# Grouped experts with fetches by token, and the high halves of the masked scores read in place as a strided stationary operand

### What does this kernel compute?

```python
x = layernorm(x + attention(x))
x = layernorm(x + moe(x))

# attention, per sequence: 16 heads of 8
q, k = elu(q) + 1, elu(k) + 1
context = einsum('bhtd,bhtde->bhte', q, cumsum(einsum('bhtd,bhte->bhtde', k, v)))
out = context / (einsum('bhtd,bhtd->bht', q, cumsum(k)) + 1e-6)      # then @ w_out.T + b_out

# moe, per sequence of s = 256 tokens, K = 2, E = 8, capacity = 80
expert_weights = softmax(x @ gate_w.T)
selected = top_k(expert_weights, 2)
combined_mask = those of the chosen whose count within the expert is <= capacity
dispatch = einsum('bsm,bsec->ebcm', x, dispatch_mask)
h1 = einsum('ebcm,emh->ebch', dispatch, w1)
h3 = einsum('ebcm,emh->ebch', dispatch, w3)
expert_out = einsum('ebch,ehm->ebcm', silu(h1) * h3, w2)
final = einsum('ebcm,bsec->bsm', expert_out, combine_mask)           # mask times probability
```

### Which lines change?

The work after attention is regrouped: the sequences form four groups of eight, and for each group all experts run, one chunk of 640 slots each (32 chunks). All experts' weights stay in SBUF. A chunk's result goes unscaled to DRAM by one store. Once a group's eight chunks are stored, the tokens fetch their two rows each by indirect loads (four for a sequence), and VectorE combines them with the token's row by the probabilities, and normalizes; this is laced into the chunks of the following group, and for the last group comes at the end. The up products take two PSUM tiles of three banks in turn, the down products one of two banks. The slot numbers that went through a one-hot product and DRAM are now row numbers computed for each token.

The high part of the masked scores, and of the gated values in the experts, is no longer copied: TensorE and the subtraction read the upper 16 bits of each fp32 word in place, as a bf16 view with a step of two elements. The fp32 tile of the scores is held for both halves of a sequence.

```diff
+    G = 8
+    NG = B // G
+    GS = G * CAP
+    SUB = GS // P
+    NB = NG * E
+    NZ = 3
+    HC = CAP // 2
+    HALF = E * HC
...
+        am_hi = am[:, :, :, :, :].rearrange("p h r j t -> p (h r j t)").bitcast(bf16)\
+            .rearrange("p (h r j t o) -> p h r j t o", h=2, r=R, j=J, o=2)
...
+        g_hl = g32[:, :, :, :].rearrange("p q k s -> p (q k s)").bitcast(bf16)\
+            .rearrange("p (q k s o) -> p q k s o", q=2, k=FK, o=2)
...
+        up = [ctx.enter_context(nc.psum_tensor(f"up{i}", [P, 1536], fp32)) for i in range(2)]
+        down_ps = ctx.enter_context(nc.psum_tensor("down", [P, 1024], fp32))
...
+            def store_y(nb):
+                g, e = nb // E, nb % E
+                sp.wait_ge(eo_a, nb + 1)
+                r0 = 1 + e * GS
+                sp.dma_start(y_rows[g][r0:r0 + GS, :].rearrange("(s p) c -> p s c", p=P), eo[:, nb % 2, :, :])\
+                    .then_inc(y_stored[nb % 2], 16)
...
-                    pool.wait_ge(ya, n(b, YA, f"hi{h}{r}"))
+                    pool.wait_ge(yv, n(b, YV, f"am{h}{r}"))
...
-                    g.tensor_tensor(am_hl[:, 1, r, :, :], am32[:, r, :, :], am_hl[:, 0, r, :, :], ALU.subtract)\
+                    g.tensor_tensor(am_lo[:, r, :, :], am32[:, h, r, :, :], am_hi[:, h, r, :, :, 1], ALU.subtract)\
...
-                def prob_parts():
-
-                    pool.wait_ge(zv, n(bz, ZV, "pr"))
-                    if since(bz, 2):
-                        pool.wait_ge(dt, prev2(bz, DT, "i1"))
-                    pool.sem_inc(passed_p, 1)
-                    parts = aux[:, par, :, :]
-                    g.tensor_copy(parts[:, :, 0:E], pr[:, :, :]).then_inc(zp, 1)
-                    pool.wait_ge(zp, n(bz, ZP, "ph"))
-                    g.tensor_tensor(pres[:, :, :], pr[:, :, :], parts[:, :, 0:E], ALU.subtract).then_inc(zp, 1)
-                    pool.wait_ge(zp, n(bz, ZP, "r1"))
-                    pool.sem_inc(passed_p, 1)
-                    g.tensor_copy(parts[:, :, E:2 * E], pres[:, :, :]).then_inc(zp, 1)
-                    pool.wait_ge(zp, n(bz, ZP, "pm"))
-                    g.tensor_tensor(parts[:, :, 2 * E:3 * E], pres[:, :, :], parts[:, :, E:2 * E], ALU.subtract)\
...
-            def add_rows(nb, c, par, cpar):
-                pool.wait_ge(eo_v, nb + 1)
...
+            def gather(q):
+                gp = q // G
+                if q % G == 0:
+                    for stored in y_stored:
+                        pool.wait_ge(stored, (gp + 1) * E // 2 * 16)
+                if q >= 2:
+                    pool.wait_ge(cv, n(q - 2, CV, "z1"))
...
-                    g.indirect_dma_start(
-                        out=acc, out_offset=bass.IndirectOffsetOnAxis(
-                            ap=idx[:, par, c * SUB + s:c * SUB + s + 1], axis=0),
-                        in_=eo[:, cpar, s, :], in_offset=None, compute_op=ALU.add).then_inc(added[cpar], 16)
...
+                for k in range(K_TOP):
+                    for h in range(2):
+                        g.indirect_dma_start(
+                            out=yg[:, q % 2, k, h, :], out_offset=None, in_=y_rows[gp],
+                            in_offset=bass.IndirectOffsetOnAxis(ap=idx[:, q, k, h:h + 1], axis=0))\
+                            .then_inc(gathered[q % 2], 16)
...
+            gather(0)
+            for q in range(B):
+                if q + 1 < B:
+                    gather(q + 1)
+                rstd_c(q)
...
-                def slot_info(q):
-                    if isinstance(bd, int) and bd == 0:
...
-                    v.tensor_tensor(rows_out[:, 4 * q:4 * q + 4, :],
-                                    p_d[0:NAUX, 0:HALF].rearrange("p (e c) -> p e c", c=CAP),
-                                    aux_mask[0:NAUX, 4 * q:4 * q + 4, :], ALU.mult).then_inc(dv, 1)
...
+            def gate_chunk(nb):
+                p = nb % 2
                 for k in range(FK):
+                    u = nb * FK + k
+                    dve.wait_ge(silu_a, u + 1)
+                    if nb >= 2 and k == 0:
+                        dve.wait_ge(down_t, nb - 1)
...
+                    h3 = up[k % 2][:, GS:2 * GS] if k < 3 else up[1][0:FT, 0:GS]
+                    v.tensor_tensor(g32[0:rows, p, k, :], sil[0:rows, k % 2, :], h3, ALU.mult).then_inc(gate_v, 1)
...
+                        low_part(nb, k - 1)
+
+            def low_part(nb, k):
+                p, rows = nb % 2, P if k < 3 else FT
+                dve.wait_ge(gate_v, nb * FK + k + 1)
+                low = gl[:, p, k, :] if k < 3 else g_hl[FT:2 * FT, p, k, :, 1]
+                v.tensor_tensor(low, g32[0:rows, p, k, :], g_hl[0:rows, p, k, :, 1], ALU.subtract).then_inc(low_v, 1)
...
+            def combine(q):
+                p = q % 2
+                dve.wait_ge(gathered[p], (q // 2 + 1) * 4 * 16)
+                dve.wait_ge(x1_loaded[p], (q // 2 + 1) * 16)
+                if q >= NZ:
+                    dve.wait_ge(out_stored[q % NZ], q // NZ * 16)
+                for h in range(2):
+                    ins = v.scalar_tensor_tensor(out=zc[:, q % NZ, h, :], in0=yg[:, p, 0, h, :],
+                                                 scalar=prob[:, q, h, 0:1], in1=x1c[:, p, h, :],
+                                                 op0=ALU.mult, op1=ALU.add)
+                ins.then_inc(cv, 1)
...
+            for nb in range(NB):
+                q = nb - E - 1
+                if q >= 0:
+                    combine(q)
+                gate_chunk(nb)
+                if q >= 0:
+                    combine_second(q)
+                    statistics_c(q)
+                low_part(nb, FK - 1)
+                if q >= 0:
+                    variance_c(q)
+            for q in range(NB - E - 1, B):
+                combine(q)
+                combine_second(q)
+                statistics_c(q)
+                variance_c(q)
...
-                def scores_high(h, r):
-
-                    act.wait_ge(yv, n(b, YV, f"am{h}{r}"))
-                    if h:
-                        act.wait_ge(yt, n(b, YT, f"ctx0{r}"))
-                    elif since(b, 1):
-                        act.wait_ge(yt, prev(b, YT, f"ctx1{r}"))
-                    a.activation(am_hl[:, 0, r, :, :], am32[:, r, :, :], ACT.Copy).then_inc(ya, 1)
...
+            def evacuate(nb):
+                act.wait_ge(down_t, nb + 1)
+                if nb >= 2:
+                    act.wait_ge(y_stored[nb % 2], nb // 2 * 16)
+                a.activation(eo[:, nb % 2, :, :].rearrange("p s m -> p (s m)"), down_ps[:, 0:GS], ACT.Copy)\
+                    .then_inc(eo_a, 1)
...
-                        hi, lo = am_hl[:, 0, r, j, :], am_hl[:, 1, r, j, :]
+                        hi, lo = am_hi[:, h, r, j, :, 1], am_lo[:, r, j, :]
...
-                    m = NAUX if part == "i" else C
-                    src = {"i": aux, "h": x1h, "l": x1l}[part]
+                    src = {"h": x1h, "l": x1l}[part]
...
+            def up_half(nb, e, k, part):
+                g = nb // E
+                u = nb * FK + k
+                if u >= 2 and part == 0:
+                    pe.wait_ge(gate_v, u - 1)
+                w0 = (k + 3 * part) * P if k < 3 else 6 * P
+                lo, hi = part * GS, (part + 1) * GS
+                while lo < hi:
+                    end = min(hi, (lo // 512 + 1) * 512)
+                    o_ = up[k % 2][:, lo:end]
+                    s0 = g * GS + lo - part * GS
+                    xh_, xl_ = (xd[:, e, s0:s0 + end - lo] for xd in (xdh, xdl))
+                    t.matmul(o_, wh[:, e, w0:w0 + P], xh_, start=True, stop=False)
+                    t.matmul(o_, wh[:, e, w0:w0 + P], xl_, start=False, stop=False)
+                    ins = t.matmul(o_, wl[:, e, w0:w0 + P], xh_, start=False, stop=True)
+                    lo = end
+                return ins
...
+                        t.matmul(o_, g_hl[:, p, k, ss, 1], wh[:, e, w], start=(k == 0), stop=False)
+                        t.matmul(o_, g_hl[:, p, k, ss, 1], wl[:, e, w], start=False, stop=False)
+                        t.matmul(o_, gl[:, p, k, ss], wh[:, e, w], start=False, stop=False)
...
+            for nb in range(NB):
+                up_chunk(nb)
+                if nb:
+                    down_chunk(nb - 1)
+            down_chunk(NB - 1)
...
```

More of the change, by code:

```diff
@@ L204, in build @@
[L204 to L211, removed]
+        WC = 2 * F + FK * C
+        wst = sb("wst", [P, WC])
+        wh = sb("wh", [P, E, WC], bf16)
+        wl = sb("wl", [P, E, WC], bf16)
+        am32 = am
@@ L212, in build @@
+        crs = sb("crs", [P, 2, 2])
+        cnm = sb("cnm", [P, 2, 2])
+        cnmr = sb("cnmr", [P, 2, 2])
+        up = [ctx.enter_context(nc.psum_tensor(f"up{i}", [P, 1536], fp32)) for i in range(2)]
+        down_ps = ctx.enter_context(nc.psum_tensor("down", [P, 1024], fp32))
+        bank = [t[:, 512 * i:512 * (i + 1)] for t, k in ((up[0], 3), (up[1], 3), (down_ps, 2)) for i in range(k)]
         p_qkv = bank[0]
@@ L256, in build @@
         gate_v = sem("gate_v")
```

(147 more changed lines are left out.)

555 lines of the change are left out of this document (182 added, 373 removed).

### What does the profiler show before the change?

The page is one execution under the profiler, slowest core; times in us unless marked ns, Lnnn a source line. Parts: engine busy times, 40 slices in busy tenths (PEclk is TensorE's granted clock), DMA queues, the critical chain, the costliest instruction groups (busy, mean ns, idle before and its releaser), DMA issues. The chain is left out here.

```text
span 1075.7 us, 31881 instructions
## 1 busy us (share of the span) xinstructions
PE 888.2 (83%) x9024; PEld 571.0 (53%) x9064; DVE 827.1 (77%) x1993; ACT 660.3 (61%) x1506; POOL 832.6 (77%) x928
## 2 busy tenths in 40 slices
PE   4888898988989989899898967997989889898900
PEld 2656565665665656566566632554555546455500
DVE  4599888988898888988888964876868677685625
ACT  4667777777776777767777744554545445454408
POOL 6778788787887888878878752878787787888754
PEclk9997666666676676766767657999989899998955
DMA  0030000000000000000010001334343343423355
GB/s 28 22 99 19 23 27 16 21 26 21 27 16 21 27 21 27 16 21 27 16 32 16 24 13 39 56 31 60 31 63 56 34 58 30 59 26 33 31 117 220
DMA packets 66892, 41.55 MB, mean 39 GB/s; under 512 B 14666, under 2 KB 64588, under 8 KB 66844
## 3 DMA queue, kind: packets, MB, share of 16 engines
q0 software_dynamic: 23040, 10.50, 10.7%
q1 hardware_dynamic: 43804, 30.46, 9.4%
HBM read 19.68 MB, written 21.25 MB: 38 GB/s over the span
## 5 line engine op out<-in xcount | busy, mean ns | idle before, releaser
L619 POOL DMA_INDIRECT acc<-eo,idx x160 | 266.8, 1667 | 82.0 <-issue 67.7
L547 POOL TENSOR_TENSOR am<-am 128x512 bf16<-128x512 f32 x192 | 247.1, 1306 | 74.9 <-ACT am L1131 71.7
L728 DVE TENSOR_TENSOR am<-bank,tri 128x512 f32<-128x512 f32 x256 | 171.3, 681 | 36.2 <-PE bank L1358 33.6
L1220 ACT ACTIVATE sil<-bank 128x512 f32<-128x512 f32 (+1 forms) x160 | 95.2, 595 | 124.0 <-PE bank L1508 118.6
L1131 ACT ACTIVATE am<-am 128x512 bf16<-128x512 f32 x256 | 157.5, 623 | 18.0 <-DVE am L728 15.9
L949 DVE TENSOR_TENSOR am<-sil,bank 128x512 f32<-128x512 f32 (+1 forms) x160 | 108.4, 683 | 41.9 <-ACT sil L1220 41.1
L1358 PE MATMUL bank<-qkT 32*128 32x128 bf16 x1024 | 132.1, 291 | 2.6 <-DVE am L728 1.6
L1212 ACT ACTIVATE gh<-am 128x512 bf16<-128x512 f32 (+1 forms) x160 | 99.7, 623 | 50.0 <-DVE am L949 49.2
L1507 PE MATMUL bank<-xdl,wh 128*128 (+1 forms) x280 | 107.9, 385 | 10.9 <-issue 5.9
L1506 PE MATMUL bank<-xdh,wh 128*128 (+1 forms) x240 | 92.3, 384 | 24.2 <-DVE am L949 24.1
L1376 PE MATMUL bank<-vh,am 128*128 128x9 bf16 x1024 | 101.9, 171 | 7.8 <-DVE s L746 3.6
(11 more groups left out here) (164 smaller groups left out, 2292.2 us busy)
## 6 DMA issues: line engine op xcount, KB each, us to landing
wst<-w SPq DMA_DIRECT2D x24, 192.0 KB
xT<-x_t SPq DMA_DIRECT2D x32, 128.0 KB, 2.1
x<-x SPq DMA_DIRECT2D x32, 128.0 KB, 2.1
acc<-x SPq DMA_DIRECT2D x32, 128.0 KB, 1.8
xdh<-acc SPq DMA_DIRECT2D x8, 512.0 KB, 4.1
out<-xdh SPq DMA_DIRECT2D x8, 512.0 KB, 2.8
acc<-eo,idx POOLq DMA_INDIRECT x160, 3.3
acc<-zrow SPq DMA_DIRECT2D x1, 1280.0 KB, 6.9
```

The costliest lines, as they stand in the source:

```text
L547: g.tensor_tensor(am_hl[:, 1, r, :, :], am32[:, r, :, :], am_hl[:, 0, r, :, :], ALU.subtract)\
L619: g.indirect_dma_start(out=acc, out_offset=bass.IndirectOffsetOnAxis(ap=idx[:, par, c * SUB + s:c * SUB + s + 1], axis=0), in_=eo[:, cpar, ...
L728: v.tensor_tensor(am32[:, r, :, :], p_sc[r % 2][:, :].rearrange("p (j t) -> p j t", j=J), m, ALU.mult).then_inc(yv, 1)
```

### How fast was the old version?

| | before |
|---|---|
| median of three runs | 1083.65 us (1081.9 to 1085.42) |
| span of the profiled execution | 1075.7 us |
| TensorE matmul busy | 888.2 us (83%) |
| VectorE busy | 827.1 us (77%) |
| GpSimd busy | 832.6 us (77%) |
| ScalarE busy | 660.3 us (61%) |

### What did the forecast say?

Attention was taken as bound by its score-to-context chain, the experts by GpSimd's adding transfers. From 1083.65 us, 55 us gained in attention and 26 in experts and tail gave about 1003 us, range 945 to 1060.

### Faster or slower?

The edit cost 2.0% of the run time.

The kernel is slower: 1104.34 us (1103.02 to 1104.43 over four runs) against 1082.78 us, a ratio of 1.0199 with a 95% interval of 1.0159 to 1.0239. The profiled span is 1101.3 us, 25.6 us more than before.

What follows compares the result with a forecast made beforehand.

Steps and rivals of the forecast that it cites:

- Attention is held by the chain scores, mask, high copy, low part, context: Attention: no engine is full; ScalarE's high copy delays GpSimd's low parts, ahead of which GpSimd idles 74.9 of 130 us.
- 55 us are gained in attention: Attention: removing the copy hop, a buffer wait and small work gains 55 us; TensorE's busy share caps it near 75.
- TensorE's clock: Attention: the share of full speed granted to TensorE, given as 0.68 in the profile before the change.
- The experts and the tail take 405 us instead of 431: From attention's end, put at about 645 us, to the kernel's end: 405 us instead of 431, so 26 us gained.
- 32 chunks, with the start: Experts: VectorE leads at about 9.7 us a chunk, 7.4 for gates and low parts plus combining; 32 chunks take 310 us.
- three boundaries: Experts: at three group boundaries the combine waits in order for a store and four gathers, about 8 us each.
- tail: After the last chunk: 32 gathers at 1.97 us, 63 us, and about 8 us more to the last store.
- The tail's 32 gathers cost what the old transfers did: Tail: each gather takes the old adding transfer's time and gap, 1.97 us, so 32 take 63 us.
- GpSimd's adding transfers are the limit of the experts before: Experts before the change: GpSimd limits, with 160 adding transfers taking 266.8 us busy plus 82.0 us idle.
- The strongest way to the other side, slow strided loads: Strided stationary operand: 3,328 loads at twice 103 ns add up to 343 us; if 40% shows, the kernel ends near 1140 us.

### Why was the prediction wrong?

It said 1003 us (945 to 1060), 81 us faster; the kernel took 1104.34 us, 2% slower. The main cause is order, not work: operations that the change put into the engines' in-order queues stand ahead of operations on which the next step depends. In attention there are two, a copy of a dispatch product on ScalarE behind an exponential that waits for TensorE, and the row numbers on VectorE ahead of the second feature operation (the elu of queries and keys). With both moved out of the way and nothing removed the kernel took 1057.3 us, 47 us less, and was 2.2% faster than before. In the experts it is the combining, which VectorE takes up before the next gates although the group's first gather has not begun; there it idles 11.01, 8.95 and 9.10 us at the three steps from one group to the next. With the combining one chunk later the kernel took 1071.75 us, 32.6 us less. The two moves in attention, or the later combining by itself, turn the loss into a gain. All three together were not run. (These kernels were timed later than the change; by their ratios to the kernel before, timed beside each, the gains are 45 and 31 us.)

Step by step, where a slot is one sequence's turn of the pipeline in attention:

- *Attention is held by the chain scores, mask, high copy, low part, context.* Wrong. It was read from GpSimd's 74.9 us of idle time behind ScalarE's copies. That idle time was worth little on the loop that sets the slot. With the scores read in place in the kernel before, so that the copies go and the scores are held for both halves, it took 1065.63 us, only 1.1% less (slot 18.92 to 18.46 us, attention 15 us shorter), and GpSimd idled 52.5 us behind VectorE instead. TensorE still waited up to 1.9 us in a slot for the low part of the stacked features, which the copies do not feed.
- *So 55 us are gained in attention, out of the 75 that TensorE's idle time allows.* This is the step that failed most: attention lost 18.1 us. The sum counted what goes and put no price on the places of what comes. The copy behind the exponential made TensorE wait 0.98 us in the middle of a slot, and the row numbers delayed the features by 0.6 us, and by 2.0 us once the other wait was gone. Moved alone they gave back 10 and 17 us, together 47. Even then attention ended at 630.3 us instead of 657.0 before, a gain of 27 us: even with the new operations out of the way the 55 were about twice too large.
- *TensorE's clock* was taken as it stood, at 0.68; with the wait in the middle of the slot it was granted 0.54. The first theory, that the lower clock costs clearly more than the wait itself, did not hold. In the kernel before, with such a wait of 0.98 us put in, the clock fell to 0.54 too, and the slot grew by 1.1 us. In the changed kernel, with the row numbers already moved, taking the wait away raised the clock from 0.53 to 0.64 and saved 0.95 us a slot. But what the clock alone costs is not shown. In the middle of the stage TensorE's products took 0.9 us less per slot in the second case and 1.6 us more in the first, while its idle time changed by 0.1 and 0.4 us, both downwards. Wait and clock came and went together.
- *The experts and the tail take 405 us instead of 431.* They took 426.2 instead of 418.7. The base was too long, since attention was said to end at 645 us, by GpSimd's last operation, while TensorE and ScalarE still made dispatch products until 657.0. The terms, where a boundary is the step from one group's last chunk to the next group's first:

| term | forecast us | measured us |
|---|---|---|
| 32 chunks, with the start | 310 | 24.3 + 338.6 - 31.4 = 331.5 |
| three boundaries | 24 | 20.50 + 21.02 + 19.90 - 3 x 10.02 = 31.4 |
| tail | 71 | 63.2 |

  (24.3 us from the last dispatch copy to the first result, 338.6 us from there to the last.) A chunk costs 10.02 us, near the 9.7 of the forecast, but by luck: between boundaries the distance is nearly the same without combining (10.02 to 10.40 in the first group) and with it. From 880 to 960 us TensorE is busy 74.81 of 80 us at a clock of 1.00 and VectorE 61.16, or 7.7 us a chunk, so TensorE leads, not VectorE. The start was not in the sum. The boundary was seen, and sized at 8 instead of 10.5 us.
- *The tail's 32 gathers cost what the old transfers did, 1.97 us with the gap.* Too much: an adding transfer took GpSimd 1.67 us and a fetch 1.03, and with gaps and the operations of the norm between them the tail's fetches took 50.9 us instead of 63. The copy and store of the last result ahead of them, 4 us, were not in the sum.
- *GpSimd's adding transfers are the limit of the experts before.* Not tested by a run. From 800 to 880 us GpSimd was busy 64.40 of 80 us and TensorE 70.57. Four transfers, with what stands between them, took 9.1 us for a chunk of 512 slots (160 of them between 674.9 and 1036.3 us); between boundaries 512 slots now take 8.0 us.
- *The strongest way to the other side, slow strided loads,* did not happen: context products follow each other at 0.02 to 0.03 us with packed and with strided weights. The kernel ended on the other side by a way that was partly named (the boundaries) and partly not (the order in attention). The Trainium skill ("TensorE: Matmul & The Clock Gate", section "Weight-path perf modes — Fast Weight Load (FWL) and DoubleRow") says that the fast weight load reads four chunks of 32 columns, packed or strided, and that it is on for 128 weights of a type other than FP32. The trace agrees, for a step of two bf16 elements: 0.02 to 0.03 us from product to product in both kernels.

### What carries over to other kernels?

When a change takes work off an engine and puts other work on one, the price of the new work is set by its place in the queue: for each inserted operation, ask what it waits for, and which operation behind it is on the loop. Idle time that ends with a certain releaser is worth its length only if the engine that idles is itself what the next step waits for: here 74.9 us of it, removed at its cause, shortened attention by 15 us. Two such waits can hide each other, so that either mend alone shows little (10 and 17 us here, and 47 together): after a mend, look where the wait went before dropping the theory. And when a wait and the clock change together, compare the busy and the idle time of a slot before saying which of the two was paid.

### What did the runs show of the hardware?

- Reading the upper half of fp32 words in place as the stationary operand, a step of two bf16 elements, cost TensorE nothing that the spacing of the products shows (0.02 to 0.03 us), and the kernel before with this alone, which saves ScalarE's copies, was 1.1% faster.
- A wait of about 1 us put into the middle of a slot of 19 us brought the granted clock from 0.68 to 0.54 in the kernel before, although TensorE was idle less in all (12.6 of 130 us instead of 15.3): its idle time was split differently, not longer. In the changed kernel, which has such a wait, the clock was 0.54 too, and taking the wait away brought it to 0.63. What the clock itself cost was not measured apart from the wait.
- VectorE's small product of two SBUF tiles (128 x 32) took 0.19 us when it began after GpSimd's subtractions, and 0.98 us when it lay beside one. With the scores read in place in the kernel before, the larger subtraction on VectorE (128 x 512) took 1.53 us when GpSimd's had begun 0.07 us ahead of it, and 0.68 us when it began 0.24 us ahead of GpSimd's. The Trainium skill ("SBUF — State Buffer", section "Who interferes with whom") says that a VectorE instruction with two SBUF inputs contends with a GpSimd instruction that reads SBUF, and that the order of issue decides who blocks. The trace agrees, by these four durations.
